# Layer 2's key projections: made in layer 1's threshold search and kept in DRAM

## The chip, the cores and the metric

The kernel runs on one core of a Trainium2 chip. The metric is the device time of one execution in microseconds (us). Before the change it is 686.54 us, the median of 3 runs (685.38 to 686.84). TensorE multiplies matrices (its weight loads are a row of their own, PEld), VectorE (DVE), ScalarE (ACT) and GpSimd (POOL) work on elements, and SyncE (SP) issues most of the DMAs.

## The reference

Two transformer layers over 32 batches of 128 tokens of width 128. Each has a cross-attention to a context (16 heads of width 8) and a mixture of 8 experts, both gated by a tanh and added to x. `_layernorm` has no weights.

```python
x = x + tanh(g_xattn[0]) * L0_xattn(_layernorm(x), ctx_1024)      # with biases and an output projection
x = x + tanh(g_ffn[0])   * L0_ffn(_layernorm(x))                  # each expert takes its T // E best tokens
x = x + tanh(g_xattn[1]) * L1_xattn(_layernorm(x), ctx_1024)      # no biases, no output projection
x = x + tanh(g_ffn[1])   * L1_ffn(_layernorm(x))                  # each token takes its 2 best experts

def L1_xattn(x, context, Wq, Wkv):        # layer 2 of this text
    q = x @ Wq
    k, v = split(context @ Wkv, 2)        # the keys depend on the context alone
    attn = softmax(einsum('bihd,bjhd->bhij', q, k) * D ** -0.5)
    return einsum('bhij,bjhd->bihd', attn, v)

def L0_ffn(x, Wg, W1, W2):                # layer 1's experts
    probs = softmax(x @ Wg)
    top_idx = top_k(probs.T, T // E)      # the threshold search finds each expert's limit
    ...                                   # a token goes to the best expert that selected it, else to its best
```

## The kernel before

**Stages.** The program runs layer 1's attention, the choice of tokens by layer 1's experts, those experts, layer 2's attention with the routing of its experts beside it, and layer 2's experts. The order of all work is written out by hand: each engine has its own list of instructions, and semaphores join the lists. An instruction that waits holds up all that stands behind it on its engine.

**Attention slots.** Batches go in 16 pairs of 256 tokens a layer. `pair_slots` runs slots p from -4 on; a slot works on several pairs at once, at different steps: pair(4) gets its statistics and its context load, pair(3) its projections, pair(2) its value projection and the loads of its spread queries and keys, pair(1) the score maxima, pair(0) and pair(-1) the scores, exponentials and value products, pairs -2 and -3 the rest. In the slot of its projections TensorE multiplies the pair's context with WK (L992) and its normalised rows with WQ (L994) into the two halves of one bank; ScalarE copies the bank to a 16-bit high half (L763 with a bias in layer 1, L766 in layer 2, both into HL, a part of XT_HL_WR); VectorE makes the 16-bit low half, the rest after the high half (L1384, L1388). SP writes the halves to DRAM (`spread`, L486, three DMAs that carry queries and keys together: high, high, low), and in the next slot loads them back in the layout of the scores, QS (four DMAs, L473) and KS (one, L474). The maxima of the scores are VectorE's (L1397), the exponentials ScalarE's (L730). The value projection (L981) uses the same context tile CT, four buffers of 128 x 256, which SP loads by `context` (L458) once the projections and values of earlier pairs are done.

**The threshold search.** After layer 1's attention, VectorE shifts the router's logits (`shifted`), ScalarE makes the exponentials, VectorE normalises, TensorE transposes the probabilities (L899). Then 15 rounds narrow down each expert's limit, two bits a round. In a round VectorE counts the values above two candidates (L1706) and ScalarE those above the third (L845, a Sign pass with a sum). TensorE adds the counts up over the tokens (L1158, `counted`), and VectorE picks the next candidates from the sums (L1713, L1715). After round 8 the low bits are put in. The threshold found goes over TensorE once more (L899), and VectorE ranks the tokens and writes the lists that layer 1's experts gather by. On SP's queue stands the DMA of the pads (L500, 1056 KB from DRAM to DRAM), issued at `shifted`, and then the writes of layer 1's expert results; ACT's, PE's and POOL's queues hold nothing else between `shifted` and the gathers.

**What else is named.** `WSQ` holds the square weights, layer 2's WK is `WSQ[:, 5, :]`. `ST` and `MB` are the two pairs of banks of the scores and of the maxima, idle in the search. `casts` makes four 16-bit constants on VectorE before the probabilities. `AHEAD` are layer 2's first two pairs, whose context is loaded behind the stores of layer 1's experts.

## Time and profile before

| | us |
|---|---|
| median of 3 runs (lowest to highest) | 686.54 (685.38 to 686.84) |
| profiled execution, its device time | 686.88 |
| its span in the trace | 685.3 |
| TensorE busy (weight loads) | 550.1 (451.0) |
| VectorE busy | 488.9 |
| ScalarE busy | 382.8 |
| GpSimd busy | 307.5 |

The span runs from the first to the last event of the trace; the device time is 1.58 us more. Busy times are of the whole span. Matmuls are pipelined, so a busy TensorE isn't TensorE at its peak, and two rows of matmuls may overlap. The stages stand in the span at about these places: layer 1's attention to 205, the search to 236, ranking and lists to 264, layer 1's experts to 324, layer 2's attention to 512, layer 2's experts to the end.

### The profile page before, as it was taken

What the parts mean: (1) busy time and instruction counts of PE and PEld (TensorE: products, weight loads), DVE (VectorE), ACT (ScalarE), POOL (GpSimd) and SP (SyncE); (2) the same over time, 40 slices, a digit from 0 to 9 for tenths busy, and PEclk for the clock granted to TensorE, in tenths of its full rate; (3) what the DMA queues carried; (4) which work ended last, traced back from release to release, by engine and by line L of the source; (5) the groups of instructions that cost most, each with busy time, mean ns of one, the idle gap of its engine ahead of it and who ended that gap; (6) DMA issues with size and microseconds to landing.
All of it is one profiled execution on the core that took longest, in us unless ns stands there. A gap on an engine that the chain in (4) does not pass through costs nothing.

```text
span 685.3 us, 17427 instructions
## 1 busy us (share of the span) xinstructions
PE 550.1 (80%) x5765; PEld 451.0 (66%) x5765; DVE 488.9 (71%) x1575; ACT 382.8 (56%) x940; POOL 307.5 (45%) x431
## 2 busy tenths in 40 slices
PE   7789999999861105987669998999878899999991
PEld 5666777776550005977646776676557889999991
DVE  5988898987538795552588999999985663436432
ACT  2167777777743202652136676767656766767660
POOL 5512332320120006773765222846577677656452
PEclk9899999999995555999889999999998999999997
DMA  5345344443001001443455555624122232255432
GB/s 168 97 141 144 103 137 142 124 132 103 18 24 64 2 0 42 109 108 73 130 135 162 158 169 147 200 86 143 54 66 70 71 95 84 82 171 160 130 105 89
DMA packets 99864, 72.59 MB, mean 106 GB/s; under 512 B 13272, under 2 KB 93272, under 8 KB 99752
## 3 DMA queue, kind: packets, MB, share of 16 engines
q1 hardware_dynamic: 88496, 53.64, 27.1%
q0 software_dynamic: 6816, 14.10, 7.2%
q10 hardware_dynamic: 4464, 3.73, 2.0%
q8 instruction: 48, 0.79, 0.5%
q14 instruction: 40, 0.33, 0.2%
HBM read 42.14 MB, written 29.85 MB: 105 GB/s over the span
## 4 chain that ended last, share of the span: by engine, by line
PE 50%; DVE 22%; issue 10%; ACT 7%; DMA 7%; POOL 3%; SPq 1%; DVEq 0%; POOLq 0%; ACTq 0%
PE bank L1191 11%; PE bank L1213 9%; PE bank L899 7%; PE bank L1059 5%; PE bank L937 5%; DVE MX L1397 5%; PE bank L920 4%; DMA PT<-normed,LIST 2%; DVE PT L1706 2%; POOL PT L673 2%; PE bank L1021 2%; ACT PT L730 2%; ACT OT L783 2%; ACT XT_HL_WR L763 2%; PE bank L1205 1%
## 5 line engine op out<-in xcount | busy, mean ns | idle before, releaser
L730 ACT ACTIVATE PT<-bank 128x512 f32<-128x512 f32 x256 | 152.2, 598 | 95.8 <-PE bank L920 94.3
L1397 DVE TENSOR_REDUCE MX<-bank 128x4 f32<-128x512 f32 x256 | 172.7, 681 | 20.3 <-PE bank L937 18.3
L937 PE MATMUL bank<-KS,QS_N 96*128 96x128 f16 x1024 | 102.8, 224 | 14.3 <-DVE MX L1397 7.8
L1191 PE MATMUL bank<-XGT,XT_HL_WR 128*128 128x256 f32 (+1 forms) x468 | 101.4, 354 | 0.2 <-issue 0.2
L937 PEld LDWEIGHTS bank<-KS,QS_N 96*128 96x128 f16 x1024 | 75.8, 102 | 37.4 <-DVE MX L1397 15.4
L690 POOL DMA_INDIRECT returned<-PT,META_ROW x78 | 77.4, 992 | 49.2 <-ACT PT L880 33.3
L920 PE MATMUL bank<-QS_N,KS 98*128 98x512 f16 x256 | 97.7, 386 | 1.0 <-DMA QS_N<-MH 0.5
L1191 PEld LDWEIGHTS bank<-XGT,XT_HL_WR 128*128 128x128 f32 x468 | 79.6, 198 | 6.9 <-issue 0.5
L645 POOL DMA_INDIRECT dispatched<-N,SLOT x64 | 63.9, 998 | 34.4 <-DVE N L1337 16.0
L1213 PEld LDWEIGHTS bank<-WALL,HT 128*128 128x128 f32 x624 | 75.4, 192 | 4.3 <-issue 2.4
L1213 PE MATMUL bank<-WALL,HT 128*128 x624 | 76.2, 275 | 1.4 <-DVE PT L1824 1.1
L1059 PE MATMUL bank<-PT,VA 128*32 128x128 f32 x2048 | 70.1, 278 | 0.7 <-ACT PT L730 0.7
L856 ACT ACTIVATE XGT<-bank 128x128 f32<-128x128 f32 (+1 forms) x78 | 25.8, 331 | 80.1 <-PE bank L899 77.8
L673 POOL DMA_INDIRECT PT<-normed,LIST x39 | 38.4, 986 | 70.7 <-DVE LIST L1774 59.1
L1059 PEld LDWEIGHTS bank<-PT,VA 128*32 128x32 f32 x2048 | 52.6, 110 | 18.9 <-issue 11.4
L1799 DVE COPY XT_HL_WR<-WALL 128x512 f32 (+1 forms) x78 | 35.2, 452 | 41.8 <-PE bank L1205 23.0
L869 ACT ACTIVATE HT<-bank,XT_HL_WR 128x256 f32<-128x256 f32 x156 | 62.5, 468 | 0.0
L588 POOL TENSOR_SCALAR MINUS<-MV_N 128x2 f32<-128x2 f32 x32 | 7.6, 238 | 120.7 <-DVE MV_N L1269 120.3
L1824 DVE TENSOR_TENSOR PT<-bank,WALL 128x256 f32<-128x256 f32 x39 | 16.6, 424 | 55.0 <-PE bank L1213 54.8
L640 POOL DMA_INDIRECT HT<-returned,SLOT x32 | 31.5, 983 | 17.8 <-DMA returned<-PT 9.2
L899 PE MATMUL bank<-CONST,PT 128*128 128x128 f32 x117 | 28.0, 294 | 10.1 <-DMA PT<-normed,LIST 4.8
L796 ACT ACTIVATE N<-X,OFFSET_N,RSTD_N 128x128 f32<-128x128 f32 x64 | 27.8, 483 | 9.0 <-POOL OFFSET_N L591 9.0
(244 smaller groups left out, 1006.9 us busy)
## 6 DMA issues: line engine op xcount, KB each, us to landing
spread<-XT_HL_WR SPq DMA_DIRECT2D x96, 128.0 KB
QS_N<-spread SPq DMA_DIRECT2D x128, 48.0 KB
KS<-spread SPq DMA_DIRECT2D x32, 192.0 KB
PT<-dispatched SPq DMA_DIRECT2D x39, 132.0 KB
WALL<-in_w SPq DMA_DIRECT2D x8, 578.0 KB
CT<-in_ctx SPq DMA_DIRECT2D x32, 128.0 KB, 2.7
returned<-PT SPq DMA_DIRECT2D x39, 64.0 KB
WALL<-in_w ACTq DMA_DIRECT2D x8, 256.0 KB, 2.9
```

Of the source, the lines that this page charges most:

```text
L645: pool.indirect_dma_start(xs[:, :], bass.IndirectOffsetOnAxis(ap=SLOT[:, k, b:b + 1], axis=0), N[:, b, :], None).then_inc(SCAT[d.k], 16)
L673: pool.indirect_dma_start(XG6[:, i % 6, 0:D], None, normed[:, :], bass.IndirectOffsetOnAxis(ap=LIST[:, i:i + 1], axis=0)).then_inc(XA[i % ...
L690: pool.indirect_dma_start(ys[1][:, :], bass.IndirectOffsetOnAxis(ap=META_ROW[:, a.f, c:c + 1], axis=0), YS[:, a.f, c, :], None).then_inc(S ...
L730: nc.scalar.activation(PT[:, c, 4 * g:4 * g + 4, :].rearrange("p j q -> p (j q)"), ST[i % 2][:, :], ACT.Exp, scale=SCALE[layer]).then_inc( ...
L869: last = nc.scalar.activation(HT[:, a.u, m, :], bank[2 * a.u + m // 2][:, TILE * (m % 2):TILE * (m % 2) + TILE], ACT.Gelu, bias=WR[:, a.t, ...
L899: return nc.tensor.transpose(to, of, ident[0:n, 0:n])
L920: nc.tensor.matmul(ST[i % 2][:, :].rearrange("p (j q) -> p j q", j=J), KS[0:98, x.r, g, c * P:(c + 1) * P], QS[0:98, x.r, J * g:J * g + J, ...
L937: last = nc.tensor.matmul(MB[i % 2][:, j * P:(j + 1) * P], QS[0:96, m.r, J * g + j, c * P:(c + 1) * P], KS[0:96, m.r, g, c * P:(c + 1) * P ...
L1059: last = nc.tensor.matmul(PA[32 * g:32 * g + 32, 256 * c + P * (j // 2):256 * c + P * (j // 2) + P], VA[:, b.r, c, head(g, j), :], PT[:, c ...
L1191: last = nc.tensor.matmul(bank[2 * a.u + m // 2][:, n * (m % 2):n * (m % 2) + n], WR[:, a.t, m * P:(m + 1) * P], XGT[:, a.u, 0:n], start=T ...
L1213: last = nc.tensor.matmul(PA[:, c * D:(c + 1) * D], HT[:, a.u, m, c * P:(c + 1) * P], WALL[:, bass.ds(r + (W1COLS[1] + m * D), D)], start= ...
L1397: V.tensor_reduce(out=MX[:, m.u, 2 * J * g + c:2 * J * (g + 1):2], in_=MB[i % 2][:, :].rearrange("p (j k) -> p j k", j=J), op=ALU.max, axi ...
```

## The change

Layer 2's keys are no longer made in its attention slots. A new DRAM tensor `keys1` holds the three 16-bit parts of the keys of all 16 pairs. While the search of layer 1 runs:

- SP, behind the pads, loads the context of pairs 0 to 3 at once and that of pair k + 4 behind the writes of pair k (`first_keys`); the three writes of pair k (high, high, low, 64 KB each) wait for its low half.
- TensorE issues project(0) ahead of the first count; behind count t it issues less_high(t - 1) and project(t + 1). project(k) is the fp32 product of WK and the context. less_high(k) repeats it in another bank and adds minus the high half there, by a 16-bit product with the new constant `MINUS_ONE`, so that the bank holds the rest.
- ScalarE, behind the Sign pass of round t, copies the rest of pair t - 2 to its low half and the projection of pair t to its high half. The last ones follow the 15th round. The halves take four places in HL by turns.
- VectorE makes `MINUS_ONE` in `casts`; before layer 1's expert tiles it waits until all keys are written, and SP does so behind the stores of the tiles.

In layer 2's slots the product with WK goes; ScalarE's copy, VectorE's subtraction and the three writes work on the 256 query columns alone; KS is loaded from `keys1`. The context is then used by the value product alone: TensorE waits for its load there, and SP issues the load of pair n once the value product of pair n - 2 is done, where it waited for the projections of pair n - 2 and the values of pair n - 4.

```diff
@@ -189,6 +189,7 @@
           for k, rows in enumerate((TILES[0] * P, PAD_ROW + TILES[1] * TILE))]
...
     spread = nc.dram_tensor("spread", [2, 2, G, J, HD, 3, 2 * P], F16, kind="Internal").ap()
+    keys1 = nc.dram_tensor("keys1", [PAIRS, G, J, HD, 3, 2 * P], F16, kind="Internal").ap()

...

@@ -212,6 +213,7 @@
         BEFORE = sb("BEFORE", [P, P], BF16)
...
         SAME = sb("SAME", [P, P], BF16)
+        MINUS_ONE = sb("MINUS_ONE", [P, P], F16)
         ROWS = sb("ROWS", [P, rows_in.shape[1]], I32)
...
...
+        PRE_X, KEY_WRITTEN = (pre_x0, pre_x1, pre_x2, pre_x3), (key_w0, key_w1, key_w2, key_w3)
@@ -412,6 +416,12 @@
             elif a.g < TILES[0] and a.i >= 4:
...

+
+        def key_half(k, part):
+
+            at = 2 * P * (k // 2 % 2)
+            return HL[:, k % 2, part, at:at + 2 * P]
+
         LAST = Pair(1, 3, 3)
...

@@ -453,8 +463,11 @@
             AHEAD = (PAIRS, PAIRS + 1)
...
             def context(n):
-                sp.wait_ge(qk_done, before(n.g - 1) if n.g not in AHEAD else PAIRS)
-                sp.wait_ge(v_done, before(n.g - 3))
+                if n.g < PAIRS:
+                    sp.wait_ge(qk_done, before(n.g - 1))
+                    sp.wait_ge(v_done, before(n.g - 3))
+                elif n.g not in AHEAD:
+                    sp.wait_ge(v_done, n.g - 1)
                 sp.dma_start(CT[:, n.r, :], ctx_in[:, n.b * P:(n.b + 2) * P]).then_inc(CXS[n.u], 16)
...
             def attention_slot(p, pair):
@@ -471,7 +484,8 @@
                     rows = spread[r.u, 0].rearrange("g j d s n -> j (d s) g n")
...
                         sp.dma_start(QS[24 * j:24 * j + 24, r.r, j:H:J, :], rows[j, :, :, :]).then_inc(SPREAD[r.u], 16)
-                    sp.dma_start(KS[0:96, r.r, :, :], spread[r.u, 1].rearrange("g j d s n -> (j d s) g n")
+                    keys = spread[r.u, 1] if r.g < PAIRS else keys1[r.p]
+                    sp.dma_start(KS[0:96, r.r, :, :], keys.rearrange("g j d s n -> (j d s) g n")
                                  ).then_inc(SPREAD[r.u], 16)
...
                     context(n)
@@ -482,6 +496,10 @@

...
                         to = spread[f.u, 0, 0, 0, :, queries, :]
+                        if f.g >= PAIRS:
+                            one = bass.AP(to.tensor, to.offset, [[row, P], [1, 2 * P]])
+                            sp.dma_start(one, HL[:, f.u, part, 0:2 * P]).then_inc(WRITTEN[f.u], 16)
+                            return
                         both = bass.AP(to.tensor, to.offset, [[row, P], [P * row + (keys - queries) * 2 * P, 2], [1, 2 * P]])
...

@@ -495,15 +513,38 @@
                     sp.dma_start(normed.rearrange("(p b) d -> p b d", b=B)[:, y.b:y.b + 2, :],
...

+            def first_keys():
+
+                def load(k):
+                    if k >= 4:
+                        sp.wait_ge(key_rest, k - 3)
+                    sp.dma_start(CT[:, k % 4, :], ctx_in[:, 2 * k * P:2 * (k + 1) * P]).then_inc(PRE_X[k % 4], 16)
+
+                sp.wait_ge(v_done, PAIRS)
+                for k in range(3):
+                    load(k)
+                for k in range(PAIRS):
+                    if k + 3 < PAIRS:
+                        load(k + 3)
+                    sp.wait_ge(key_lo, k + 1)
+                    to = keys1[k, 0, 0, :, :, :]
+                    row = 3 * 2 * P
+                    for part, place in ((0, 0), (0, 1), (1, 2)):
+                        one = bass.AP(to.tensor, to.offset + place * 2 * P, [[row, P], [1, 2 * P]])
+                        sp.dma_start(one, key_half(k, part)).then_inc(KEY_WRITTEN[k % 4], 16)
+
             def first_experts():
...
                 sp.dma_start(xs.rearrange("(e r) w -> e r w", e=E)[:, 0:TILE, :], pads_in).then_inc(pads, 16)
+                first_keys()
                 for i in range(TILES[0]):
...
                     context(Pair(1, 0, k))
+                for k in range(4):
+                    sp.wait_ge(KEY_WRITTEN[k], 48 * PAIRS // 4)

...

@@ -763,7 +804,7 @@
                                 last = nc.scalar.activation(HL[:, f.u, 0, 256 * k:256 * k + 256], PG[:, 256 * k:256 * k + 256],
...
                         else:
-                            last = nc.scalar.activation(HL[:, f.u, 0, :], PG[:, :], ACT.Copy)
+                            last = nc.scalar.activation(HL[:, f.u, 0, 0:2 * P], PG[:, 0:2 * P], ACT.Copy)
                         last.then_inc(hi_done, 1)
...
                         act.wait_ge(ok_t, z.g + 1)
@@ -839,6 +880,19 @@
                 if layer == 0:
...
                     nc.scalar.activation(PR[:, :, :], PR[:, :, :], ACT.Exp).then_inc(exp_e, 1)
+
+                    def high(k):
+                        act.wait_ge(key_done, k + 1)
+                        if k >= 4:
+                            act.wait_ge(KEY_WRITTEN[k % 4], 48 * (k // 4))
+                        nc.scalar.activation(key_half(k, 0), ST[k % 2][:, 0:2 * P], ACT.Copy).then_inc(key_hi, 1)
+
+                    def low(k):
+                        act.wait_ge(key_rest, k + 1)
+                        nc.scalar.activation(key_half(k, 1), MB[k % 2][:, 0:2 * P], ACT.Copy).then_inc(key_lo, 1)
+
+                    act.wait_ge(WRITTEN[0], 48 * PAIRS // 2)
+                    act.wait_ge(WRITTEN[1], 48 * PAIRS // 2)
                     for t in range(ROUNDS):
...
                         act.wait_ge(counted, t + 1)
@@ -847,6 +901,12 @@
                         if t == 0:
...
                             nc.scalar.activation(LOWS[:, :], LOW_I[:, :], ACT.Copy).then_inc(lows_ready, 1)
+                        if t >= 2:
+                            low(t - 2)
+                        high(t)
+                    high(PAIRS - 1)
+                    for k in range(ROUNDS - 2, PAIRS):
+                        low(k)

...
                     if a := tile(1):
@@ -973,6 +1033,8 @@
                     if ending:
...
                     if r:
+                        if layer == 1:
+                            pe.wait_ge(CXS[r.u], 16 * (r.h + 1))
                         pe.wait_ge(front_kept, f.g + 1 if f else r.g + 1)
...
                         if y:
@@ -985,11 +1047,13 @@
                     scores_for_maxima(3)
...
                     if f:
-                        pe.wait_ge(CXS[f.u], 16 * (f.h + 1))
+                        if layer == 0:
+                            pe.wait_ge(CXS[f.u], 16 * (f.h + 1))
                         pe.wait_ge(hl_done, f.g)
...
                             pe.wait_ge(m_split, a.g + 1)
-                        nc.tensor.matmul(PG[:, 256:512], WK, CT[:, f.r, :], start=True, stop=True)
+                        if layer == 0:
+                            nc.tensor.matmul(PG[:, 256:512], WK, CT[:, f.r, :], start=True, stop=True)
                         pe.wait_ge(front_kept, f.g + 1)
...
                     if z and layer == 0:
@@ -1147,15 +1211,38 @@

...
                 if layer == 0:
-                    pe.wait_ge(set_dve, 15)
+                    pe.wait_ge(set_dve, 16)
                     pe.wait_ge(mask_ready, 1)
...
                     last.then_inc(counted, 1)
+
+                    def project(k):
+                        if k == 0:
+                            pe.wait_ge(exp_done, 8 * PAIRS)
+                            pe.wait_ge(m_read, 8 * PAIRS)
+                        pe.wait_ge(PRE_X[k % 4], 16 * (k // 4 + 1))
+                        pe.wait_ge(key_hi, before(k - 1))
+                        nc.tensor.matmul(ST[k % 2][:, 0:2 * P], WSQ[:, 5, :], CT[:, k % 4, :], start=True,
+                                         stop=True).then_inc(key_done, 1)
+
+                    def less_high(k):
+                        pe.wait_ge(key_lo, before(k - 1))
+                        pe.wait_ge(key_hi, k + 1)
+                        nc.tensor.matmul(MB[k % 2][:, 0:2 * P], WSQ[:, 5, :], CT[:, k % 4, :], start=True, stop=False)
+                        nc.tensor.matmul(MB[k % 2][:, 0:2 * P], MINUS_ONE[:, :], key_half(k, 0), start=False,
+                                         stop=True).then_inc(key_rest, 1)
+
+                    project(0)
                     for t in range(ROUNDS):
...
                         nc.tensor.matmul(PO[:, 0:CANDS], SAME[:, :], COUNT[:, :], start=True, stop=True).then_inc(counted, 1)
+                        if t >= 1:
+                            less_high(t - 1)
+                        project(t + 1)
+                    for k in range(ROUNDS - 1, PAIRS):
+                        less_high(k)
                     pe.wait_ge(mask_ready, ROUNDS + 2)
...
                     pe.wait_ge(mask_ready, ROUNDS + 4)
@@ -1260,7 +1347,8 @@
                 V.tensor_copy(ONES[:, :], const("ones")).then_inc(set_dve, 1)
...
                 V.tensor_copy(SHARE[:, :], const("region_share")).then_inc(set_dve, 1)
-                dve.wait_ge(set_dve, 15)
+                V.tensor_scalar(out=MINUS_ONE[:, :], in0=ident, scalar1=-1.0, scalar2=None, op0=ALU.mult).then_inc(set_dve, 1)
+                dve.wait_ge(set_dve, 16)

...
                 V.bn_stats(out=tmp[:, 0, :], in_=batch(pair, 0))
@@ -1385,7 +1473,7 @@
                                                               scalar=VEC[:, D + k:D + k + 1],
...
                         else:
-                            last = V.tensor_tensor(out=HL[:, f.u, 1, :], in0=PG[:, :], in1=HL[:, f.u, 0, :], op=ALU.subtract)
+                            last = V.tensor_tensor(out=HL[:, f.u, 1, 0:2 * P], in0=PG[:, 0:2 * P], in1=HL[:, f.u, 0, 0:2 * P], op=ALU.subtract)
                         last.then_inc(hl_done, 1)
...
                     def maxima(i):
@@ -1786,6 +1874,9 @@
                 W, hid = WCOLS[layer], HID[layer]
...
                     dve.wait_ge(w_loaded, 16 * E)
+                else:
+                    for k in range(4):
+                        dve.wait_ge(KEY_WRITTEN[k], 48 * PAIRS // 4)
                 columns = {}
...
                 def slot(tile):

```

## Rows read from the trace of the kernel before

**Rows 1.** Windows: length, busy us and instructions of each engine, granted clock, DMA share, GB/s.
```profile
209.00:236.00 27.00, 2.79 (x15) 1.55 (x15) 22.57 (x126) 9.33 (x31) 0.00 (x0) 0.50 0.07 28
...
360.00:400.00 40.00, 37.41 (x523) 27.62 (x516) 37.86 (x107) 27.01 (x59) 15.95 (x29) 0.98 0.56 164
400.00:447.00 47.00, 42.42 (x585) 31.31 (x583) 45.46 (x140) 33.81 (x78) 22.05 (x37) 1.00 0.57 169
```

**Rows 2.** Timeline of one search round: start, duration, engine, line, operation, tiles.
```profile
212.51 0.51 ACT L845 ACTIVATE PT<-PT,CAND 128x256 f32<-128x256 f32 x1 [1.11 <-DVE CAND L1715]
...
212.92 0.19 ACT L845 ACTIVATION_READ_ACCUMULATOR PT<-PT,CAND 128x1 bf16 x1
...
213.46 0.19 PE L1158 MATMUL bank<-COUNT,SAME 128*128 128x3 bf16 x1 [1.52 <-DVE PT L1706]
...
213.96 0.22 DVE L1715 SCALAR_TENSOR_TENSOR CAND<-CONST,NPASS,PRE 128x3 f32<-128x3 f32 x1
214.22 0.51 ACT L845 ACTIVATE PT<-PT,CAND 128x256 f32<-128x256 f32 x1 [1.11 <-DVE CAND L1715]
```

**Rows 3.** Timeline, TensorE: the first count, the last, and the threshold's product.
```profile
209.90 0.18 PE L1158 MATMUL bank<-COUNT,SAME 128*128 128x3 bf16 x1 [1.77 <-DVE PT L1706]
...
234.87 0.18 PE L1158 MATMUL bank<-COUNT,SAME 128*128 128x3 bf16 x1 [1.52 <-DVE PT L1706]
236.03 0.27 PE L899 MATMUL bank<-CONST,FOUND 8*128 8x8 f32 x1 [0.98 <-DVE FOUND L1731]
```

**Rows 4.** Groups by line and form, 360 to 480: busy us, mean ns, idle before.
```profile
L1388 DVE TENSOR_TENSOR XT_HL_WR<-bank,XT_HL_WR 128x512 f16<-128x512 f32 x12 | 8.2, 684 | 0.2 <-ACT XT_HL_WR L766 0.2
...
L766 ACT ACTIVATE XT_HL_WR<-bank 128x512 f16<-128x512 f32 x12 | 7.1, 591 | 0.0
...
L1475 DVE TENSOR_TENSOR OK<-bank,RC 128x256 f32<-128x256 f32 x11 | 4.7, 424 | 0.4
...
L740 ACT ACTIVATE XT_HL_WR<-bank 128x256 f32<-128x256 f32 x12 | 4.5, 378 | 0.0
```

**Rows 5.** The chain in order of time (start, us, what), two pieces of layer 1's experts.
```profile
267.12 0.87 PE bank L1191 x4
...
315.56 0.46 PE bank L1191 x4
```

**Rows 6.** Windows around these two pieces.
```profile
266.00:268.00 2.00, 1.98 (x9) 1.68 (x8) 0.80 (x2) 1.01 (x1) 1.49 (x2) 0.50 0.15 41
315.00:316.00 1.00, 1.00 (x11) 1.00 (x11) 0.29 (x1) 0.39 (x1) 0.00 (x0) 1.00 0.24 67
```

**Rows 7.** SP's timeline, the first writes of layer 2.
```profile
329.77 1.42 SPq L486 DMA_DIRECT2D spread<-XT_HL_WR  x3
```

**Rows 8.** The tile CT: its 32 loads, from issue to landing.
```profile
DMA to landing us min/median/max: 2.2/2.7/3.5
```

**Rows 9.** SP's timeline, 198 to 212.
```profile
205.41 0.82 SPq L500 DMA_DIRECT2D dispatched<-in_pads  x1
```

**Rows 10.** A window behind the issue of the pads.
```profile
211.00:211.25 0.25, 0.00 (x0) 0.00 (x0) 0.25 (x3) 0.25 (x2) 0.00 (x0) 0.50 2.08 901
```

**Rows 11.** DMA issues, 0 to 30: size, median us from issue to landing.
```profile
CONST<-in_const SPq DMA_DIRECT2D x1, 559.5 KB, 4.9
...
WG<-in_wg SPq DMA_DIRECT2D x1, 8.0 KB, 4.8
```

**Rows 12.** The chain in order of time, two pieces of layer 2's attention.
```profile
327.36 0.49 PE bank L992 x2
...
434.17 0.66 DVE XT_HL_WR L1388
```

**Rows 13.** Waits, 326 to 515: us in total, times, longest.
```profile
PEld bank L899 <- ACT VA L754: 5.1, 11, 1.2
```

More of the change, by code:

```diff
@@ L325, in program @@
          xg_t, xg_kept, h_done, gelu_done, y_done, y_kept, sc0, sc1, sc2, sc3, sc4, sc5, sc6, sc7, yl0, yl1, yl2, yl3, xa0, xa1, xa2, xa3, xa4, xa5, so0, so1, so2, so3, yg0, yg1, yg2, yg3, yg4, yg5, yg6, yg7, combined, stored,
-         settled, g_shift, g_exp, g_mask, g_rank, g_read, g_sum, g_slot, g_weight, scat0, scat1, scat2, scat3, scat4, scat5, totals, order_ready, order_t, ordered, yl4, yl5, summed, picked, y_scaled) = (
+         settled, g_shift, g_exp, g_mask, g_rank, g_read, g_sum, g_slot, g_weight, scat0, scat1, scat2, scat3, scat4, scat5, totals, order_ready, order_t, ordered, yl4, yl5, summed, picked, y_scaled, pre_x0, pre_x1, pre_x2, pre_x3, key_done, key_hi, key_rest, key_lo, key_w0, key_w1, key_w2, key_w3) = (
             ctx.enter_context(nc.semaphore(n)) for n in """loaded x_first x_second rest_loaded x_loaded experts_loaded cx0 cx1 x_stats x_rstd x_norm front_t
@@ L332, in program @@
             meta xg_t xg_kept h_done gelu_done y_done y_kept sc0 sc1 sc2 sc3 sc4 sc5 sc6 sc7 yl0 yl1 yl2 yl3 xa0 xa1 xa2 xa3 xa4 xa5 so0 so1 so2 so3 yg0 yg1 yg2 yg3 yg4 yg5 yg6 yg7 combined stored settled
-            g_shift g_exp g_mask g_rank g_read g_sum g_slot g_weight scat0 scat1 scat2 scat3 scat4 scat5 totals order_ready order_t ordered yl4 yl5 summed picked y_scaled""".split())
+            g_shift g_exp g_mask g_rank g_read g_sum g_slot g_weight scat0 scat1 scat2 scat3 scat4 scat5 totals order_ready order_t ordered yl4 yl5 summed picked y_scaled
+            pre_x0 pre_x1 pre_x2 pre_x3 key_done key_hi key_rest key_lo key_w0 key_w1 key_w2 key_w3""".split())
         WRITTEN, SPREAD = (written0, written1), (spread0, spread1)
+        PRE_X, KEY_WRITTEN = (pre_x0, pre_x1, pre_x2, pre_x3), (key_w0, key_w1, key_w2, key_w3)
         SHF, CXS, XGS = (shift0, shift1), (cx0, cx1), (xg0, xg1, xg2)
```

## The prediction

> **What bounds the kernel now.** I read the table of windows first, to cut the span into stages. The change touches two. One is the threshold search of layer 1 (209 to 236): VectorE is busy for 22.6 of its 27 us, ScalarE for 9.3, TensorE for 2.8, and the granted clock is 0.50, the lower level of 1.2 GHz [rows 1]. The other is the attention of layer 2: from 360 to 400 TensorE is busy for 37.4 of 40 us and VectorE for 37.9, from 400 to 447 VectorE for 45.5 of 47 [rows 1]. So the change takes work out of a stage where two engines are full and puts it into one where two have room.
>
> Room by share is not room in the chain, so the timeline of one search round comes next [rows 2]. A round is a closed loop: ScalarE's Sign pass and VectorE's two counting passes start together at 212.51, the count product runs on TensorE at 213.46, VectorE has the new candidates at 213.96, and the next round starts at 214.22, 1.71 us after the last. ScalarE is done 0.60 us after the start of the round (212.92 + 0.19). From a count's start to the next round is 0.76. The first count starts at 209.90, the last (the 15th) at 234.87, and the product that hands the threshold on at 236.03, 1.16 us behind it [rows 3]. The 14 rounds between take 24.97: 13 of 1.71 and one longer (2.74, where the low bits come in). Whatever stands ahead of a count in TensorE's order and is late pushes the whole search, and everything later waits for the search.
>
> **Added in the search, and its path.** ScalarE gets two 128x256 copies a round, 0.38 each by layer 2's copy of that size [rows 4]: 0.60 + 0.76 = 1.4 of 1.71, so they fit. TensorE gets two fp32 products of 256 columns and one 16-bit product. Two fp32 products of 128 columns, the same column count as one of 256, take 0.87 us on the chain at 267 and 0.46 at 315 [rows 5]; the granted clock there is 0.50 and 1.00 [rows 6]. The 16-bit product I estimate at a quarter of that (0.22 and 0.11). With the count (0.19) a round is 2.1 us on TensorE at the lower level and 1.2 at the upper one. VectorE's one cast (MINUS_ONE) falls into a wait for ScalarE and is nothing.
>
> The path to the end is SP's. TensorE issues project(t+1) and then count(t+1), in order, and project(k) waits for its load of CT. SP issues load(k+4) only after the three writes of pair k, and these wait for low(k), which ScalarE runs in round k+2. Measured from the start of round k+2:
> - Sign 0.60, low(k) 0.38 and a wake: 1.03.
> - SP wakes (0.07) and issues three writes, 1.42 in a row in the quiet start of layer 2 [rows 7]: 2.52; a gap, 2.57.
> - The load lands 2.7 later, the median of 32 loads of this size (2.2 to 3.5) [rows 8]: 5.27.
> - project(k+4): 0.46 and two hand-overs of 0.05: count(k+4) starts at 5.85, the next round 0.76 later, at 6.6.
>
> That is three rounds in 6.6 us where three now take 5.12. At the lower clock level the product is 0.41 longer: 7.0. Rounds 3 to 15 are four such cycles: 26.4 against 12 × 1.71 + 1.03 = 21.5 now, so +4.9 (upper level) or +6.5 (lower). In rounds 1 and 2 the clock is still low, and TensorE's 2.1 and its hand-overs push the next count by some 0.4 each: +0.5 to +1.0. I take **+5.8**, nearer the upper level, since the added products keep TensorE busy nearly all of a round until the clock rises, as it did between 267 and 315 [rows 6]. Bounds: landing 2.2 at the upper level gives a cycle of 6.1 and +3.3; landing 3.5 at the lower gives 7.8 and +10.2.
>
> **The start.** The first loads stand on SP's queue behind the 1056 KB of pads, issued at 205.41 for 0.82 us [rows 9]. The pads' bytes are still moving between 211.00 and 211.25, six us after their issue [rows 10]. Near the kernel's start a load of 8 KB, issued right behind one of 559.5 KB, landed in 4.8 us where the large one took 4.9 [rows 11]: it came in behind it. So CT(0), issued at 206.3, lands at about 212.0, project(0) takes 0.87 at the low level and count(0) starts at 213.0 instead of 209.90: **+3.1**. Bounds: a load that isn't held lands 2.2 after issue, at 208.5, and its product is over by 209.4: nothing. One that takes its 2.2 after the last pad bytes gives +4.6.
> The Trainium skill bears on this term (DMA: Bandwidth & Descriptors, Queues, rings and completion order): on each DMA engine the descriptors of one queue are consumed in ring order. By that rule the load is held, and the sum keeps the +3.1; the trace agrees as far as the 8 KB load shows it.
>
> **The end of the search.** project(15) follows the last count, and its load hangs on low(11) in round 13, so it ends 5.8 after that round's start: 1.4 after the search's result (two rounds of 2.2). Behind it come high(15) on ScalarE (0.43), low(13) (0.38), which less_high(15) waits for, and less_high(15) itself (0.57 or 1.1); only then can TensorE move the threshold, 2.9 to 3.4 after the result instead of 0.40 (236.03 less 234.87 + 0.76). **+2.7**, bounds 2.2 and 3.5. The last writes land during the 28 us of ranking that follow, so VectorE's new wait for them is nothing, nor are SP's waits behind the tiles' stores.
>
> **Removed in layer 2.** Per pair: one fp32 product (0.43 to 0.49, 0.49 where it stands on the chain at 327.36 [rows 12]), 0.21 of ScalarE's copy (591 to 378 ns), 0.26 of VectorE's subtraction (684 to 424, the 128x256 row nearest to it) [rows 4], and half the bytes of three writes. Where the chain runs over VectorE (400 to 447) the subtraction stands on it, 0.66 at 434.17 [rows 12]: four pairs, 4 × 0.3 = 1.2. Where it runs over TensorE and ScalarE (360 to 400 and most of 447 to 485) the product goes out ahead of a wait: TensorE already waits 11 times, 5.1 us in all, for ScalarE's VA copy right behind these products [rows 13], and gets there earlier only to wait longer. Nothing there but a few tenths: 0.4. In the entry (326 to 357) the steps are in series: the product twice (0.37 of the first, since the query's copy of 0.38 then shows, and 0.43), the copy 0.21, the subtraction 0.26, shorter landings of the writes about 0.6: 1.9. Sum **-3.5**. Bounds: nothing, and -8, where each of 16 pairs gives its product back (16 × 0.43 = 6.9) and the entry's other steps 1.1. The context loads now wait for the value product of two slots ahead; SP waits in the same slot for the later query copy anyway, so this costs nothing. If that cover is gone, it is up to 0.5 a slot.
>
> **Sum.** +5.8 + 3.1 + 2.7 - 3.5 = +8.1 on the profiled execution's 686.88, that is 695.0; it lay 0.34 above the median of the runs, so 694.7.
>
> **Rivals.**
> - *Free in the search.* The loop closes at 1.71 if the load reaches TensorE in time, that is if it lands within 1.2 us of its issue. For it: both engines' idle shares. Against it: the shortest landing in the trace is 2.2 [rows 8]. Then the search costs about 0.5 and layer 2 gives 3.5: 683.5, faster. It decides below 1.2 us; I give 0.12, also for loops in the order that I misread.
> - *TensorE sets every slot of layer 2.* Each pair gives 0.43 back, -8 in all. For it: TensorE's 37.4 of 40 us. Against it: the wait for VA [rows 13]. 686.5 + 11.6 - 8 = 690.1. 0.12.
> - *The clock stays low through the search.* The gaps at project's wait keep TensorE at 1.2 GHz: loop +7.5, start 3.1, tail 3.2, less 3.5: 696.8; with landings at 3.5 some 700. For it: the level is 0.50 through the whole search now [rows 1]. 0.14.
> The skill's rule on it (TensorE: Matmul & The Clock Gate, Part 1: The HAM clock gate) is that the throttled state is the default and activity releases it. By that the loop term would be the upper level's +5.4, and the sum 0.4 lower; the rise between 267 and 315 agrees.
>
> **How the numbers follow.** The forecast has 0.62, and its own range is 690 to 699 (start 0.5 to 4.6, loop 3.3 to 8). The three rivals have 0.12, 0.12 and 0.14. The 8-in-10 range runs from 687.5 to 701: below it lies the free search, above it long landings at the low clock. About 0.2% (1.4 us) is what a measurement of this kernel tells from no change. Faster by more is the free search and a small part of the second rival with cheap search terms: 0.12. Within it: 0.05. Slower: 0.83.
>
> **What would show it.** Counts some 2.2 us apart instead of 1.71, with TensorE idle before project and that idle ended by the load of CT; the first count near 213; a gap of 3 to 4 us between the last count and the threshold product; ranking and layer 1's experts unchanged in length; layer 2's attention 3 to 4 us shorter. The prediction is wrong if count follows count at 1.71 with project done in time, or if layer 2's slots shrink by 0.4 each.

## The result, and the profile of the changed kernel

The changed kernel takes 696.2 us (median of 9 runs, 693.0 to 699.0) against 686.4: ratio 1.0149 [1.0126, 1.0171], so 1.5% slower. Its profiled execution took 697.46 us, its span 694.4. Of the 10.6 us between the two profiled executions 9.1 lie in the span and 1.5 around it. The table cuts the span of each kernel at the same events, as the engines' timelines have them: *to pads* ends where SP issues the pads, *start* at the first count, *loop* at the 15th, *tail* at the threshold's product, *rank* at the first gather of layer 1's experts, *experts 1* at layer 2's first addition into X, *entry* at layer 2's first value product, *slots* at its first expert product.

| us | to pads | start | loop | tail | rank | experts 1 | entry | slots | experts 2 | span |
|---|---|---|---|---|---|---|---|---|---|---|
| before | 205.41 | 4.49 | 24.97 | 1.16 | 24.74 | 62.93 | 35.61 | 159.20 | 166.79 | 685.3 |
| after | 205.90 | 9.59 | 30.69 | 3.57 | 24.47 | 63.60 | 32.89 | 156.60 | 167.09 | 694.4 |
| e1 | 205.27 | 4.49 | 29.55 | 3.58 | 24.46 | 63.47 | 32.70 | 157.75 | 166.73 | 688.0 |
| e12 | 206.53 | 9.35 | 29.94 | 3.76 | 24.47 | 63.17 | 32.05 | 155.40 | 167.03 | 691.7 |
| e2 | 205.82 | 10.82 | 25.70 | 2.80 | 24.47 | 62.76 | 32.61 | 156.07 | 166.35 | 687.4 |
| e3 | 207.34 | 4.48 | 27.45 | 2.80 | 24.59 | 62.57 | 32.58 | 158.20 | 166.69 | 686.7 |
| e8 | 205.85 | 9.55 | 27.10 | 3.61 | 24.47 | 63.94 | 32.68 | 156.67 | 166.43 | 690.3 |
| e9 | 206.38 | 4.48 | 27.24 | 1.97 | 24.47 | 63.40 | 32.58 | 155.26 | 166.72 | 682.5 |
| e4 | 204.51 | 4.49 | 27.26 | 1.24 | 24.50 | 62.95 | 32.25 | 156.60 | 166.30 | 680.1 |
| e10 | 204.55 | 4.11 | 25.90 | 1.24 | 24.46 | 63.21 | 32.02 | 155.45 | 166.96 | 677.9 |
| e5 | 206.66 | 4.49 | 24.99 | 1.16 | 24.73 | 62.68 | 33.96 | 156.50 | 166.73 | 681.9 |
| e6 | 206.23 | 4.49 | 25.00 | 1.16 | 24.73 | 62.91 | 33.37 | 157.21 | 166.10 | 681.2 |
| e7 | 203.26 | 4.49 | 24.99 | 1.16 | 24.72 | 62.95 | 35.51 | 158.00 | 166.32 | 681.4 |
| e11 | 206.14 | 4.48 | 25.01 | 1.16 | 24.74 | 62.32 | 35.00 | 159.54 | 166.21 | 684.6 |

The first column, all but one cast of it ahead of the change, moves by 2 us either way from one execution to the next, and the runs of before by 3 to 5 (680.4 to 689.4). So I read the search from the table, where unchanged stretches repeat to 0.04, and layer 2 from the table and the medians together: *experts 1* and *experts 2*, unchanged too, move by 0.5 to 0.8 either way, and each row is one execution.

SP's timeline of the changed kernel (start, duration, what, count) shows where the loads stand:
```profile
205.90 0.82 SPq L538 DMA_DIRECT2D dispatched<-in_pads  x1
206.76 1.85 SPq L521 DMA_DIRECT2D CT<-in_ctx  x4
...
224.49 1.39 SPq L534 DMA_DIRECT2D keys<-XT_HL_WR  x3
225.93 0.45 SPq L521 DMA_DIRECT2D CT<-in_ctx  x1
226.43 1.42 SPq L534 DMA_DIRECT2D keys<-XT_HL_WR  x3
```
TensorE's timeline, from the first count to the threshold's product (the count's row answers to [rows 3]; in brackets the idle time ahead and what ended it):
```profile
214.51 1.19 PE L1226 MATMUL bank<-CT,WSQ 128*128 128x256 f32 x2 [5.90 <-DMA CT<-in_ctx]
215.49 0.21 PE L1240 MATMUL bank<-COUNT,SAME 128*128 128x3 bf16 x1
...
226.36 0.70 PE L1226 MATMUL bank<-CT,WSQ 128*128 128x256 f32 x2 [2.03 <-DMA CT<-in_ctx]
226.90 0.17 PE L1240 MATMUL bank<-COUNT,SAME 128*128 128x3 bf16 x1
...
228.30 0.70 PE L1226 MATMUL bank<-CT,WSQ 128*128 128x256 f32 x2 [0.59 <-DMA CT<-in_ctx]
228.84 0.17 PE L1240 MATMUL bank<-COUNT,SAME 128*128 128x3 bf16 x1
...
230.79 0.17 PE L1240 MATMUL bank<-COUNT,SAME 128*128 128x3 bf16 x1
...
246.18 0.17 PE L1240 MATMUL bank<-COUNT,SAME 128*128 128x3 bf16 x1
...
249.75 0.22 PE L959 MATMUL bank<-CONST,FOUND 8*128 8x8 f32 x1
```
The first count comes 9.59 after the pads' issue instead of 4.49; the idle time before it ends with the first load of CT. Later most late counts stand right behind a `project` (L1226) whose idle time ended with such a load. Three others (at 219.33, 221.47 and 242.13) come 2.13 to 2.15 behind the count before them with no idle time on TensorE at all: there the granted clock is at the lower level, and the added products fill the round. The waits from 204 to 252 (total, times, longest), and the row of layer 2 that answers to [rows 13], say how often:
```profile
DVE PASSED L1801 <- PE bank L1240: 13.9, 15, 4.9
...
PE bank L1226 <- DMA CT<-in_ctx: 12.7, 9, 5.9
...
PEld bank L959 <- ACT VA L795: 9.2, 11, 1.3
```
TensorE waits 12.7 us for context loads in nine places, 5.9 of it at the start. In layer 2 its wait for VA grew from 5.1 to 9.2 [rows 13]: the product taken away there turned into waiting.

Windows of the changed kernel, columns as in [rows 1]:
```profile
211.50:212.00 0.50, 0.00 (x0) 0.00 (x0) 0.00 (x0) 0.00 (x0) 0.00 (x0) 0.50 1.48 637
...
215.50:246.20 30.70, 22.42 (x83) 13.22 (x82) 20.59 (x115) 17.28 (x55) 0.00 (x0) 0.84 0.43 125
...
371.40:411.40 40.00, 36.32 (x524) 26.91 (x516) 38.02 (x110) 27.41 (x62) 16.71 (x31) 0.99 0.52 150
411.40:458.40 47.00, 40.47 (x571) 30.32 (x571) 44.01 (x139) 31.59 (x76) 21.55 (x36) 0.96 0.50 148
```
In the first row the DMA share is above 1, since this view counts a DMA packet, its time and its bytes, whole in the window in which it starts. So 318 KB of the pads start in this half microsecond (637 GB/s), 11.8 us of packet time (1.48 × 16 engines × 0.5). The pads go out in 24 packets of 45,056 bytes; these are seven, of 1.7 us each, and the last of them ends at 213.5. In the search TensorE is now busy for 22.4 of 30.7 us, and the mean clock has risen from 0.50 to 0.84; from 239.0 to 242.6 it falls back to 0.53. In layer 2 TensorE's busy time falls by 1.1 and 2.0 us against [rows 1], VectorE's stays in the first stretch and falls by 1.5 in the second.

The groups by line and form of layer 2 that answer to [rows 4] (VectorE's subtraction and ScalarE's copy, both half as wide):
```profile
L1476 DVE TENSOR_TENSOR XT_HL_WR<-bank,XT_HL_WR 128x256 f16<-128x256 f32 x12 | 5.0, 414 | 0.0
...
L807 ACT ACTIVATE XT_HL_WR<-bank 128x256 f16<-128x256 f32 x12 | 4.5, 378 | 0.0
```
They take 414 and 378 ns; from 684 and 591 that is what the forecast had.

### The profile page after: what moved, and what is told of

It is laid out like the page before. It is cut to its first block, busy times and chain, and to the rows that moved or that the text cites. A ratio compares the mean times of both kernels' runs of the same rounds, so it can differ in the third digit from the quotient of the medians.

```text
span 694.4 us, 17665 instructions
## 1 busy us (share of the span) xinstructions
PE 566.5 (82%) x5813; PEld 460.1 (66%) x5813; DVE 483.5 (70%) x1576; ACT 389.9 (56%) x972; POOL 307.6 (44%) x431
## 4 chain that ended last, share of the span: by engine, by line
PE 51%; DVE 16%; issue 9%; DMA 8%; ACT 8%; POOL 5%; SPq 2%; POOLq 0%; DVEq 0%; ACTq 0%
PE bank L1278 10%; PE bank L1300 9%; PE bank L959 7%; PE bank L1123 6%; PE bank L997 5%; PE bank L980 5%; DVE MX L1485 4%; DMA CT<-in_ctx 3%; DMA PT<-normed,LIST 3%; ACT PT L771 2%; ACT OT L824 2%; POOL PT L714 2%; ACT XT_HL_WR L804 2%; POOL HT L681 2%; PE bank L1085 2%
```

## The experiments

**The start: e1 and e12.** e1 issues the first four loads ahead of the pads:
```diff
+                first_keys()        # its first four loads, then:
                 sp.wait_ge(shifted, 1)
                 sp.dma_start(xs..., pads_in)
-                first_keys()
```


> The changed kernel with the first four context loads issued ahead of the pads instead of behind them. Theory (the first count is late because its load stands behind the pads' 1056 KB on SP's queue): the stretch from the pads' issue to the first count falls from 9.6 us to about 4.5 (before the change 4.5), the rounds stay near 2.2 us and the tail near 3.5, so 691.3 us, 5 less than the changed kernel's 696.2. Rival (the first product is slow for another reason, the low clock or the new waits on TensorE): first count still 3 us or more late, 694 or more.

689.71 us, 1.0066 [1.0043, 1.0088]. The start is 4.49 again, to the hundredth that of before: its 5.1 us were the loads' place on SP's queue. SP's timeline and TensorE's first count in e1:
```profile
202.90 1.91 SPq L521 DMA_DIRECT2D CT<-in_ctx  x4
205.27 0.82 SPq L527 DMA_DIRECT2D dispatched<-in_pads  x1
```
```profile
209.76 0.19 PE L1240 MATMUL bank<-COUNT,SAME 128*128 128x3 bf16 x1 [0.92 <-DVE PT L1794]
```
The Trainium skill (DMA: Bandwidth & Descriptors, Queues, rings and completion order) says that a queue's descriptors are consumed in ring order on each engine; by e1, and by the half of a load that e12 shows held below, the trace agrees.

Why 5.1 and not 3.1? Either four loads share the way behind the pads, or one alone is held as long. e12 holds the other three back until the first has landed:
```diff
-                for k in range(3):
+                load(0)
+                sp.wait_ge(PRE_X[0], 16)
+                for k in range(1, 3):
```


> The changed kernel, but SP issues the second, third and fourth context load only when the first has landed. It asks why the first count came 2 us later than forecast (9.6 us after the pads' issue, forecast 7.6). Theory (the four loads of 128 KB share the DMA engines behind the pads, and the first lands with the last): the first count comes 8.0 to 8.6 after the pads' issue. Rival (a load that the pads hold still takes its own 2.2 to 2.5 us after their last bytes): 9.3 to 9.7, unchanged. The second product is then up to 2 us later in either case, so the time as a whole decides nothing.

694.11 us in one run (before 688.59 beside it), start 9.35, and the first load, alone, took 7.3 (SP's timeline of e12, and its tile CT, issue to landing):
```profile
207.39 8.57 SPq L521 DMA_DIRECT2D CT<-in_ctx  x4
```
```profile
DMA to landing us min/median/max: 2.2/2.3/7.3
```
So one load alone is held about as long as the four (7.5 in the changed kernel), and sharing is out. The start is where the expectation's rival had it, but not for the rival's reason. Windows of e12 while only the pads and this load are under way, and the packets that start in the second of them:
```profile
209.00:210.40 1.40, 0.24 (x2) 0.00 (x0) 1.05 (x3) 0.20 (x1) 0.00 (x0) 0.50 0.23 47
211.90:212.90 1.00, 0.00 (x0) 0.00 (x0) 0.00 (x0) 0.10 (x1) 0.00 (x0) 0.50 0.83 360
212.90:213.50 0.60, 0.00 (x0) 0.00 (x0) 0.00 (x0) 0.00 (x0) 0.00 (x0) 0.50 0.00 0
213.50:214.50 1.00, 0.00 (x0) 0.00 (x0) 0.00 (x0) 0.00 (x0) 0.00 (x0) 0.50 0.19 66
```
```profile
DMA packets 8, 0.36 MB, mean 360 GB/s; under 512 B 0, under 2 KB 0, under 8 KB 0
```
The pads' last eight packets start at 212.1 to 212.3 and take 13.3 us together (0.83 × 16), 1.7 each, so they end at 213.7 to 214.0. Half of the load's 128 KB moves at 209.0 to 210.4 (47 GB/s), while the pads still run; the other half (66 GB/s) starts when their last packets end, and the load lands at 214.7, 0.7 behind them. In the changed kernel it lands at 214.3, 0.7 behind 213.5. So the load doesn't take its own 2.3 over again: half of it is held until the pads have really ended, which is later than the windows seem to say. Why only half of it is held was not tried.

**The loop: e2, e3 and e8.** e2 loads contexts 4 to 15 into idle buffers (HT, OT, XGT), all issued behind the pads, so that no load depends on a write:
```diff
-                for k in range(3):
+                places = ...        # in short: CT 0-1, CT 2-3, HT 4-7, HT 8-11, OT 12-13, XGT 14-15
+                for i in range(6):
                     load(i)
                 for k in range(PAIRS):
-                    if k + 3 < PAIRS:
-                        load(k + 3)
                     sp.wait_ge(key_lo, k + 1)
                     ... the three writes
```


> The changed kernel with all 16 contexts loaded up front, behind the pads, into buffers that are idle in the search, so that no load waits for the writes of an earlier pair. Theory (the loop runs over write, load and product): from the first count to the last 25.5 to 26.5 us instead of 30.7 (before the change 25.0), the threshold's product 2.7 instead of 3.6 behind the last count, the start late as before or a little later; 690.5 us. Rival (the rounds are long because TensorE or ScalarE has too much to do in them): the count-to-count distance stays above 2.0, the stretch at 29 or more, 695.

689.69 us, 1.0071 [1.0042, 1.01]. The loop falls from 30.69 to 25.70: the chain through low, the writes and the next load was worth 5.0 of the 5.7. The start grows to 10.82; that the first load now brings two contexts, with others close behind, fits but wasn't tried by itself. What is left of the loop's cost, 0.7, is in the rounds before the clock rises. e3 is e2 with CT's two loads ahead of the pads:
```diff
+                for i in range(2):
+                    load(i)
                 ... the pads
-                for i in range(6):
+                for i in range(2, 6):
                     load(i)
```


> Both of these edits together: four contexts ahead of the pads, the other twelve behind them into idle buffers. Theory: the two terms add, start +0.3, loop +1, tail +1.5 against the kernel before, layer 2 5 less: 684.5 us, about 0.3% faster than the kernel before. Rival (the gains overlap, or the added DMAs hold up something else): 688 or more.

686.5 us, 1.0014 [0.999, 1.0038]. The start is 4.48, but the loop 27.45, 1.75 more than in e2. I put that down to the loads that still stood behind the pads; e10 and the rows beside it show below how far that holds.

e8 keeps the buffers and issues each load ahead of the writes of its round:
```diff
-                for k in range(3):
+                for k in range(4):
                     load(k)
-                    if k + 3 < PAIRS:
-                        load(k + 3)
+                    if k + 4 < PAIRS:
+                        load(k + 4)
                     sp.wait_ge(key_lo, k + 1)
```


> The changed kernel with one thing moved on SP's queue: the context load of pair k + 4 is issued ahead of the three writes of pair k, where it waits only for the buffer (the second product of pair k), not for the low half. No buffers are added. Theory (the loop closes over low half, writes, load and product): the stretch from the first count to the last falls from 30.7 to 25.5 to 27, as with buffers of their own (25.7); the start stays late (9.6), the tail near 3; 691 us. Rival (the buffers themselves or the burst of early loads made that gain): 29 or more, 695.

692.34 us, 1.0094 [1.0057, 1.0131], loop 27.10: the order of load and writes alone is worth 3.6 us. That is still 1.4 more than e2: one round of 2.74, whose load took 3.6 us to land (issued at 224.44; from 228 on 2.3), is 1.1 of it, two rounds at the lower clock (0.56 from 230.4 to 234.3) are 0.5, and the last two, which wait for loads, 0.3; at the start e2 is 0.5 slower. The waits at the end are seen on SP's timeline of e8:
```profile
228.56 1.39 SPq L534 DMA_DIRECT2D keys<-XT_HL_WR  x3
229.99 0.44 SPq L521 DMA_DIRECT2D CT<-in_ctx  x1
230.48 1.39 SPq L534 DMA_DIRECT2D keys<-XT_HL_WR  x3
231.92 0.45 SPq L521 DMA_DIRECT2D CT<-in_ctx  x1
```
SP never rests here: four issues a pair take 1.92 us, more than a round of 1.71, and in e8's last rounds TensorE waits for a load again (0.2 to 0.6 each). By these figures SP can't keep up with the search in any order, as long as it issues four DMAs for each pair.

**The tail, and all three together: e9, e4 and e10.** Each moves the last `less_high` behind the threshold's product:
```diff
-                    for k in range(ROUNDS - 1, PAIRS):
-                        less_high(k)
                     pe.wait_ge(mask_ready, ROUNDS + 2)
                     transpose(PF..., FOUND...).then_inc(counted, 1)
+                    for k in range(ROUNDS - 1, PAIRS):
+                        less_high(k)
```
e9 is e8 with this and the first loads ahead of the pads; e4 is e3 with this; e10 is e4 with all loads ahead of the pads:
```diff
-                for i in range(2):
+                for i in (0, 1, 2, 3, 5):
                     load(i)
                 sp.wait_ge(shifted, 1)
+                load(4)
                 ... the pads
-                for i in range(2, 6):
-                    load(i)
```


> That move, and the first four loads ahead of the pads, and the last second products behind the threshold's product: three moves of instructions, no buffers added. Theory: start 4.5, stretch 25.5 to 27, tail 1.2, so about 683 us, 0.3 to 0.5% faster than before the change. Rival (with the start early the clock is low in more rounds and the stretch grows): stretch 28 or more, 685.5.

> As the one with both edits, and the last two of TensorE's second products are issued behind the threshold's product instead of ahead of it. Theory: the threshold's product follows the last count by 1.2 to 2.0 us (before the change 1.16; project(15) still stands between), 683.5 us. Rival (the tail is ScalarE's copies, or the moved products then hold up the ranking's own): no gain over the kernel with both edits.

> As the kernel with idle buffers and the late second products, but every context load is issued ahead of the pads. Theory (its stretch of 27.3 held a wait for the loads behind the pads): stretch 25.5 to 26, start 4.5, tail 1.2; 682 us. Rival (the added length is TensorE at the low clock): 27 again, 683.5.

e9: 684.65 us, 0.9989 [0.9964, 1.0013]. e4: 683.55, 0.9977 [0.9956, 0.9997]. e10: 683.28, 0.9965 [0.9943, 0.9987]. With the key work in the search e4 and e10 lie below before; their intervals don't tell the two apart. The tail is 1.24 in e4 and e10, against 3.57. Of these 2.3 us `less_high` ahead of the threshold in TensorE's order is 1.6 (2.80 in e3, 1.24 in e4), and the load that `project(15)` waits for is 0.8 (3.57, against 2.80 in e2 and e3). In e9 the tail stays at 1.97, since `project(15)` still waits for its load.

e10's loop is 25.90, where its theory (e3 waits for the loads behind the pads) had it, and TensorE waits for no load. But it waits for none in e3 either. What e3 waits for there is a write, on ScalarE's timeline and by its tile `keys` (issue to landing):
```profile
221.42 0.38 ACT L900 ACTIVATE XT_HL_WR<-bank 128x256 f16<-128x256 f32 x1 [1.49 <-DMA keys<-XT_HL_WR]
```
```profile
DMA to landing us min/median/max: 1.5/1.6/4.8
```
`high` waits until the first writes of keys have landed; they take up to 4.8 us in e3, where they stand on SP's queue behind the loads behind the pads, and up to 3.3 in e10. The Sign pass behind it comes late, and with it the count: 0.7 of the 1.55 us that e3's loop has over e10's. The other 0.9 are rounds at the lower clock, one at the start and two from 230.3 to 234.0. e4 has both too (its wait is 1.30). Windows of e10's loop, in its first part and in the rest:
```profile
208.70:216.60 7.90, 7.13 (x21) 4.29 (x21) 5.92 (x34) 5.05 (x16) 0.00 (x0) 0.57 0.54 203
216.60:234.60 18.00, 13.17 (x61) 7.75 (x61) 15.01 (x84) 11.85 (x41) 0.00 (x0) 1.00 0.38 111
```
and two counts from each (TensorE's timeline):
```profile
212.73 0.21 PE L1251 MATMUL bank<-COUNT,SAME 128*128 128x3 bf16 x1
214.86 0.21 PE L1251 MATMUL bank<-COUNT,SAME 128*128 128x3 bf16 x1
...
218.34 0.18 PE L1251 MATMUL bank<-COUNT,SAME 128*128 128x3 bf16 x1 [0.39 <-DVE PT L1805]
220.04 0.18 PE L1251 MATMUL bank<-COUNT,SAME 128*128 128x3 bf16 x1 [0.39 <-DVE PT L1805]
```
At the lower level (1.2 GHz) the added products fill the round and it takes 2.13 to 2.18, with no idle time ahead of the count; at the upper (2.4 GHz) it takes 1.70 as before, and TensorE waits 0.39 for VectorE. What is left of the loop's cost is the rounds before the clock rises, 0.9 us. In e3 the clock falls again for 230.3 to 234.0 (0.54), behind 10.1 us in which TensorE was busy for 6.59; what let it fall there, in e4, in e8 and in the changed kernel no run here isolates. The Trainium skill (TensorE: Matmul & The Clock Gate, Part 1: The HAM clock gate) has throttled as the default and activity as what releases it; these windows agree as to the rise.

**Layer 2: e5, e6, e7 and e11.** These leave all key work out of the search, and layer 2 reads keys that layer 1 left in DRAM, so its attention runs on other keys than before's. e11 has all of before's work in layer 2 again and differs in those keys alone, as a control. e5 has layer 2's attention as in the change; e6 puts the product with WK back, and the context loads' old waits; e7 also the full widths, e11 also the writes' bytes:
```diff
 e5  first_keys(), project, less_high, high, low: removed
-                    keys = spread[r.u, 1] if r.g < PAIRS else keys1[r.p]
+                    keys = spread[r.u, 1]
 e6
-                        if layer == 0:
                             nc.tensor.matmul(PG[:, 256:512], WK, CT[:, f.r, :], ...)
 e7
-    nc.scalar.activation(HL[:, f.u, 0, 0:2 * P], PG[:, 0:2 * P], ACT.Copy)
+    nc.scalar.activation(HL[:, f.u, 0, :], PG[:, :], ACT.Copy)      # and VectorE's subtraction alike
 e11
-    if f.g >= PAIRS:    # queries alone
+    both = ...          # queries, and keys to a third part of spread that nobody reads
```


> The changed kernel without any key work in the search: no loads, products, copies or writes there; layer 2 loads KS from what layer 1 left in its DRAM buffer, so the kernel computes layer 2 with wrong keys. It times layer 2's part of the change by itself. Forecast's theory (the product goes out ahead of a wait, the subtraction counts where VectorE sets the slots): 683 us, 3.5 less than before; by the changed kernel's windows (entry -2.7, slots -2.8) 681. Rival (TensorE sets every slot, 0.43 a pair): 678.5.

> The same, with layer 2's product with WK put back in its slots (its result unused) and the old waits of the context loads. Theory: the product is worth the entry's 0.8 us and a few tenths more, so 1 to 1.5 us above the kernel without it, 682.3. Rival (TensorE sets the slots): 4 to 7 us above it, about 685.5.

> The same as with the product back, and ScalarE's copy and VectorE's subtraction work on 512 columns again as before the change; what is left of the change in layer 2 is that the three writes carry half the bytes. Theory: the two widths are worth about 2 us (VectorE's subtraction where it sets the slots, and the entry), the writes 0.5 to 1: 685.5. Rival (the writes' bytes, on the entry's path and beside the loads of the large weights, are worth most of the gain): 683 or less.

> The kernel with product and widths back in layer 2, and its three writes carry queries and keys again, the keys into DRAM that nothing reads; KS still holds what layer 1 left, so the keys are wrong as in the three runs of layer 2. All work is that of before. If wrong keys change nothing in the time: 685.8, the kernel before, and the writes' half is then worth the 2 us between this and the kernel with all else back. Rival (the other keys route the tokens differently, and that is the 2 us): 683.5.

e5 682.55 us, 0.9968 [0.9943, 0.9992]; e6 682.24, 0.9943 [0.9917, 0.9969]; e7 683.25, 0.9968 [0.9946, 0.9989]; e11 685.21, 0.999 [0.9967, 1.0012]. The control shows that the other keys change nothing that can be measured (its interval is -2.3 to +0.8 us). With the product back the kernel is no slower than without, so the rival by which TensorE sets every slot, 4 to 7 us more, is out. In the table the widths cost 2.1 in the entry and 0.8 in the slots (e7 less e6) and the bytes 1.5 in the slots (e11 less e7). The medians say otherwise: the widths 1.0 (e7 less e6, on one chip), the bytes 1.5 to 2.0 (e11 less e7, by the ratios and by the medians, on two chips). That is nearer to e7's rival (683 or less, the writes' bytes worth most of the gain) than to its theory (685.5). These steps between neighbours lie inside each other's intervals and are not settled finely.

Where the entry gains is read from the chain in order of time. First before (two pieces beyond [rows 12]), then after, then e7:
```profile
347.98 0.28 DVE MH L1406
...
352.30 4.51 DMA KS<-spread
```
```profile
349.46 0.72 POOL RSTD L652
...
350.37 1.14 POOL HT L681
351.51 0.30 issue
351.81 0.95 POOL HT L681
...
360.94 0.28 DVE MH L1494
...
365.09 3.12 DMA KS<-keys
```
```profile
343.33 0.24 PE bank L989 x4
...
347.25 0.28 DVE MH L1478
...
351.19 3.59 DMA KS<-spread
```
From the first addition into X, the second mask (MH) begins after 24.3 us in before, 23.1 in after. With the full width (e7) the chain runs to it over TensorE, as in before; with the half it runs over GpSimd's gathers into HT, one every 1.25 us: half of the entry's gain is there, and a new limit stops it. All runs with the half have 23.0 to 23.5, e6 with its product too; with the full width it is 24.5 in e11 and 25.7 in e7, so single traces differ by more than this gain. The other half stands behind the mask: KS lands in 4.51 in before and in 3.12 here. On their chains it took 3.6 to 4.5 in e5, e6, e7, e11 and before, which read `spread`, and 2.9 to 3.4 in after, e1, e2, e3, e8 and e9, which read the kept keys (in e4, e10 and e12 KS isn't on the chain there). But an earlier load of KS on the same chains, from `spread` as well, took only 2.8 to 3.3 (before, e7, e11), so the tensor alone isn't shown to be the cause. Why was not tried; it goes some way to explain e5's long entry (33.96).

## Why the prediction was right, and where its sizes were off

694.7 was forecast, 696.2 measured, inside the range and on the right side.

- *Loop*, forecast +5.8, measured +5.7. From the third count to the last, four cycles take 26.85 (26.4 forecast), the last three 6.5, 6.6 and 6.2 (6.6 forecast). e2 takes the chain through low, writes and load away, and 5.0 us go; the order of load and writes alone is 3.6 of them (e8). What the forecast lacked: SP's four issues are also a rate, 1.92 a pair (e8), not only a step of a chain. (In before the round with the low bits takes 2.61, not 2.74, and the first one 1.85; the forecast's sum is the same.)
- *Start*, forecast +3.1, bound +4.6, measured +5.1. This is the mis-sized term. The rule was right (e1), and so was "it came in behind it": the load lands 0.7 behind the pads' last packets (e12), as the 8 KB load came in behind the large one [rows 11]. What was wrong is where the pads end. The forecast took 212.0 from a window with bytes in it [rows 10]; but 2.08 × 16 × 0.25 = 8.3 us is the time of packets that only start there, five by their bytes (901 GB/s × 0.25), 1.7 us each. So in before, too, the pads run to 212.8. In the changed kernel, where they are issued 0.5 later, they run to 213.5, and the load lands at 214.3.
- *Tail*, forecast +2.7, measured +2.4. The path was right: a late `project(15)` is 0.8 of it and `less_high` 1.6; with idle buffers and TensorE's order together, e4 and e10 bring it to 0.08.
- *Layer 2*, forecast -3.5. The table has -5.3 (entry -2.7, slots -2.6). The medians of the spans say less: for each run, the median span less that of before on its chip, less its start, loop and tail over before's, gives -3.4 (e5) to -5.7 (e4), some -4.5 on the mean of eight. So the gain was 1 to 2 us larger than forecast; by the table the entry (-1.9 forecast) and KS's landing in it are the place, by the medians the writes' bytes (some 0.6 forecast, 1.5 to 2.0 in e11 less e7), and this stays open. That the product is worth nothing in the slots was right (e6); the 0.8 that the forecast gave it in the entry didn't show either, since GpSimd's gathers set that stretch.
- *Around the span*, forecast nothing: it took 1.6 in every run of before, 1.96 to 2.5 by the medians of the kernels with the key work, 1.8 without it. Which instruction costs this is open.

So the total came out well partly by luck: a start too cheap by 2.0 and a layer 2 gain too small by 1 to 2 cancelled, with 0.7 (medians) to 1.5 (the profiled executions) around the span beside them. Of the rivals, free in the search fell (12.7 us of waits for loads), TensorE in every slot fell (e6), and the clock that stays low through the search fell (a mean of 0.84, and 1.00 in e10's later part).

The change's idea holds, its queue positions don't: with all loads ahead of the pads, into idle buffers, and `less_high` behind the threshold (e10) the same work in the same stage costs 1.0 us in the search instead of 13.2, and the kernel is 0.35% faster than before. (The table's start of 4.11 in e10 is 0.4 short, since there one load goes out between `shifted` and the pads, and the start is counted from the pads.)

## What to carry to other kernels

Work moved into a stage with idle engines costs what its transfers make of the in-order queues: place every load ahead of whatever large transfer shares its queue, and every late product behind the one that others wait for, before counting busy shares. Where a buffer's next load hangs on stores of its last contents, add the cycle up end to end and the issuing engine's time a round as well; both must be under the round. Price a load behind a large transfer at that transfer's own end, and take the end from its last packets' start plus their length, not from the last window in which bytes are counted.

## What the runs showed of the hardware that was not expected

- A 128 KB load queued behind 1056 KB landed 7.3 us after its issue (e12): half of its bytes moved at 209.0 to 210.4, beside the pads, the other half from 213.5 on, behind their last packets; without the pads ahead (e1) such a load takes 2.2 to 2.6.
- SP needs some 0.48 us for each DMA that it issues back to back (four in 1.92, e8).
- In e10 the clock stayed at 1.00 over 18.0 us with TensorE busy for 13.17 of them, in rounds with a gap of 0.39 (one of 1.30).
